# Second experts with all routed weights through DRAM, and another order of all steps, in a six-layer decoder

## The chip, the cores and the metric

The kernel runs on one core of one Trainium2 chip. The metric is the device time of one execution in microseconds (us), the median of several runs. The engines are named as the profile names them: PE is TensorE (matmuls; PEld is its weight load), DVE is VectorE, ACT is ScalarE, POOL is GpSimd, SP is SyncE, which here only issues DMAs.

## What is computed

A decoder of two layers with three parts each is applied to `x` of 2 x 512 x 128 in fp32: a gated recurrence with a convolution, a sparse context attention, a latent attention followed by the first mixture of experts, a selective scan over 16 states, a state-space filter with film modulation, and the second mixture of experts. Each part is added to its input and normalised. The part whose algorithm changes is the last:

```python
logits = xf @ gate_w.T                       # 8 experts
scores = softmax(logits); topw, topi = top_k(scores, 2)
topw = topw / (topw.sum(-1, keepdims=True) + 1e-20)
wdense = zeros((T, 8)).at[arange(T)[:, None], topi].set(topw)
hg = einsum('th,ehi->eti', xf, wg)           # inter = 176
hu = einsum('th,ehi->eti', xf, wu)
eo = einsum('eti,eih->eth', silu(hg) * hu, wd)
y = einsum('te,eth->th', wdense, eo)
shared = silu(xf @ swg) * (xf @ swu) @ swd
return y + shared
```

## The kernel before, in words

The two batch rows are two lanes, a (b = 0) and b (b = 1). Each tile has the 128 features (or 128 hidden units) on the partitions and the 512 tokens in the free axis. A third lane, w, holds what both share: filter kernels, centred weights, loads. Every engine's program is a list of named steps in each lane (`STEPS`, `STEPS_W`), and each step ends with an increment of a semaphore of its engine and lane; `done(engine, lane, name)` gives the increment and `after(engine, lane, name)` the wait for a step of another engine. Within a lane the order is that of the list. How the lanes are interleaved on each engine is written out by hand in `TURNS`: "a8 w1 a5" means eight steps of lane a, one of w, five of a. `TABLES` says before which step of ACT another activation table is loaded. There is no scheduler at run time: a step that waits holds all that stands behind it on its engine.

The second experts are written in `units` for PE, `gates` for ACT and `expert` for DVE, which also serve the first experts (prefix "f" there, "e" here). The hidden units are cut into 14 units of 128: 3 shared (SH1) and 11 routed (RB1 = 8 x 176 / 128). Unit k has a gate product `eg{k}` into the lane's bank 0 (L924), an up product `eu{k}` into bank 1 (L929), SiLU on ACT (`el{k}`), the product of both on DVE (`eu{k}` there), for routed units another product with the routing weight of the unit's experts (`ew{k}`), and a down product `ed{k+1}`, which is summed in bank 3 (L956).

The routing weights come as a 128 x 8 tile for each of four token blocks. DVE splits them into three bf16 parts (`wh1`, `wr1`, `wm1`, `wl1`), PE transposes the parts (`ewt`, four transposes, L914), ACT copies the result (`wt1`), and from that PE makes by a selection matmul the 8 x 512 weights (`ewf`, L938), which ACT copies (`ewc`) for a DMA to DRAM, and the 128 x 512 weights of the routed units 3, 4 and 5 (`ew3` to `ew5`, L945). SP then reads the weights of units 6 to 13 back from DRAM, spread over 128 partitions by a stride of zero, a DMA for each piece of an expert in a unit (13 a lane).

`lno`, `ln5` and `ln6` are normalisations. In the latent attention `mx` are the parts of the row maxima, one matmul and one reduction each; `k2` and `q2` are the products of keys and queries from which POOL (`kk` and so on) makes bf16 parts that go through DRAM into stacked rows. In the scans `by` is the input product (POOL), `aa` the decay (ACT), `sc` the scan, `hc` its product with the output row (both DVE), and `yn` the sum on PE; `dl` and `dx` are the step size and its product with the input. In the state-space part `lni`, `xb`, `fl` belong to normalisation, sparse attention and film modulation.

## Time and profile before

| | before |
|---|---|
| median of three runs | 484.58 us (484.27 to 488.21) |
| span of the profiled execution | 484.9 us |
| PE busy | 413.4 us, 85% |
| DVE busy | 333.5 us, 69% |
| ACT busy | 293.4 us, 61% |
| POOL busy | 125.2 us, 26% |
| chain that ended last | PE 58%, DVE 19%, ACT 12%, issue 5%, POOL 3%, DMA 2% |

The busy share is a mean over stages with different limits, so it says little by itself: the table of windows further down has the same by stretch. A row of a timeline gives the start, the duration, the engine, the source line, the operation, the tiles written and read with their shapes, how many instructions follow on without a gap, and in brackets the idle time ahead of them with what ended it. The span is 0.3 us above the median of the runs.

### The profile page before, as it was taken

To read this page: it belongs to the slowest core of one execution; us is meant where nothing else is said; L and a number is where in the kernel's file an instruction comes from. 1 tells how busy PE (TensorE), PEld (TensorE's weight loads), DVE (VectorE), ACT (ScalarE), POOL (GpSimd) and SP (SyncE) were. 2 spreads that over 40 slices of the span, in tenths; PEclk is the share of its full clock that TensorE was granted. 3 is DMA by queue.
4 is the path that set the end of the run, shared out by engine and by line. 5 is a ranking of instruction groups with operands and counts; after the bars stand their busy time and mean duration, and the time that the engine had idled before them with its cause. 6 is when DMAs were issued, how large, how long until landed. Compare 5 with 4: busy or idle time off the path is not lost.

```text
span 484.9 us, 5925 instructions
## 1 busy us (share of the span) xinstructions
PE 413.4 (85%) x2035; PEld 202.0 (42%) x2035; DVE 333.5 (69%) x616; ACT 293.4 (61%) x508; POOL 125.2 (26%) x129
## 2 busy tenths in 40 slices
PE   5968988888889999999977875557889899999995
PEld 2443533443345554434343221232666544544442
DVE  1386567789969953562799999899977543564454
ACT  4865697526245678889576896456347575652125
POOL 1100000000382029007966667745000200000000
PEclk9999999958789999999997996667989999999999
DMA  8950000564181000005008857979500000501401
GB/s 280 341 153 30 1 2 0 170 90 150 50 191 25 2 4 3 2 15 161 0 18 239 211 168 214 213 206 278 230 0 1 1 0 17 159 1 53 123 0 43
DMA packets 26109, 46.62 MB, mean 96 GB/s; under 512 B 7397, under 2 KB 12742, under 8 KB 24918
## 3 DMA queue, kind: packets, MB, share of 16 engines
q1 hardware_dynamic: 25972, 46.15, 33.6%
q8 instruction: 16, 0.26, 0.3%
q10 hardware_dynamic: 108, 0.10, 0.1%
q14 instruction: 13, 0.11, 0.1%
HBM read 41.13 MB, written 5.01 MB: 95 GB/s over the span
## 4 chain that ended last, share of the span: by engine, by line
PE 58%; DVE 19%; ACT 12%; issue 5%; POOL 3%; DMA 2%; SPq 1%; DVEq 0%; ACTq 0%
ACT AR L1207 7%; DVE AR L1553 7%; PE PS L924 7%; PE PS L956 6%; PE PS L929 5%; PE PS L852 4%; PE PS L838 4%; PE PS L821 3%; ACT L1203 3%; PE PS L688 3%; PE PS L1007 2%; DVE stats L1562 2%; DVE AR L1559 2%; POOL AR L2195 2%; DVE AR L1878 2%
## 5 line engine op out<-in xcount | busy, mean ns | idle before, releaser
L1207 ACT ACTIVATE AR<-PS 128x512 f32<-128x512 f32 (+3 forms) x187 | 98.9, 563 | 103.3 <-PE PS L924 49.5
L1553 DVE TENSOR_TENSOR AR<-PS,AR 128x512 f32<-128x512 f32 (+1 forms) x104 | 69.1, 675 | 49.6 <-PE PS L929 30.4
L2195 POOL TENSOR_TENSOR AR<-AR 128x512 f32<-128x512 f32 (+2 forms) x48 | 52.5, 1101 | 137.3 <-DVE AR L1553 106.7
L1207 ACT ACTIVATE AR<-AR 128x256 f32<-128x256 f32 (+3 forms) x110 | 46.7, 463 | 44.3 <-DVE AR L1553 28.0
L1203 ACT ACT_TABLE_LOAD x42 | 53.9, 1283 | 0.8
L1562 DVE TENSOR_REDUCE stats<-PS 128x1 f32<-128x512 f32 (+4 forms) x88 | 43.6, 521 | 10.3 <-PE PS L762 4.3
L1878 DVE TENSOR_TENSOR_SCAN AR<-PS,AR 128x512 f32<-128x512 f32 x32 | 38.8, 1212 | 1.3 <-ACT PS L1207 0.7
L821 PE MATMUL PS<-RR 97*128 97x512 bf16 (+3 forms) x128 | 34.1, 344 | 4.2 <-DVE stats L1562 3.3
L688 PE MATMUL PS<-AR,W_sq 128*128 128x256 f32 x88 | 27.3, 424 | 10.8 <-ACT AR L1207 6.3
L1553 DVE TENSOR_TENSOR AR<-AR 128x512 f32<-128x512 f32 (+2 forms) x48 | 32.3, 689 | 3.9 <-ACT AR L1207 2.6
L1207 ACT ACTIVATE AR<-PS,W_vec 128x256 f32<-128x256 f32 (+1 forms) x46 | 24.2, 545 | 12.6 <-PE PS L688 4.3
L838 PE MATMUL PS<-RR 100*128 100x512 bf16 (+3 forms) x128 | 29.5, 302 | 2.5 <-ACT AR L1207 2.3
L2281 POOL TENSOR_TENSOR RR<-KL,lags 128x512 f32<-128x512 f32 x24 | 29.4, 1262 | 1.2 <-PE PS L841 1.1
L929 PE MATMUL PS<-x_in,RR 128*128 128x512 f32 x56 | 28.6, 596 | 0.0
L956 PE MATMUL PS<-AR,RR 128*128 128x512 f32 x56 | 28.5, 596 | 0.0
L1207 ACT ACTIVATE PS<-AR,RA 128x512 f32<-128x512 f32 x32 | 21.5, 684 | 11.5 <-DVE AR L1878 7.7
L924 PE MATMUL PS<-x_in,RR 128*128 128x512 f32 x56 | 28.4, 595 | 0.0
L688 PEld LDWEIGHTS PS<-AR,W_sq 128*128 128x128 f32 x88 | 15.9, 201 | 24.9 <-ACT AR L1207 16.2
L824 PE MATMUL PS<-W_bf 128*128 128x256 bf16 (+1 forms) x80 | 22.5, 282 | 0.0
L852 PE MATMUL PS<-AR,Vaug 128*9 128x512 f32 (+3 forms) x256 | 21.8, 434 | 0.0
L841 PE MATMUL PS<-W_bf 128*128 128x256 bf16 (+1 forms) x80 | 20.2, 252 | 0.0
L1710 DVE TENSOR_REDUCE stats<-PS 128x1 f32<-128x384 f32 x32 | 17.5, 548 | 3.5 <-PE PS L824 3.3
(241 smaller groups left out, 712.8 us busy)
## 6 DMA issues: line engine op xcount, KB each, us to landing
AR<-scan SPq DMA_DIRECT2D x64, 256.0 KB, 3.9
RR<-in_ffn SPq DMA_DIRECT2D x1, 2688.0 KB, 11.1
RR<-in_ones SPq DMA_DIRECT2D x2, 832.0 KB
RR<-in_ones SPq DMA_DIRECT2D x2, 784.0 KB
RA<-in_moe SPq DMA_DIRECT2D x1, 1539.5 KB, 6.2
AR<-weights SPq DMA_DIRECT2D x6, 256.0 KB, 4.8
W_mla<-in_mla SPq DMA_DIRECT2D x1, 1504.0 KB, 15.9
W_late<-in_late SPq DMA_DIRECT2D x1, 1076.0 KB, 11.5
```

What stands on the lines that cost most here:

```text
L688: mm(own(b, i)[:, c], w("sq", "ones"), A(b, 1)[:, c], start=True, stop=True)\
L821: mm(ring[:, c:c + n_], Qst[b][0:MROWS, h, 128 * qt:128 * qt + 128], Kst[b][0:MROWS, h, 0:n_], start=(qt, c) == segs[0][1:], stop=False)
L838: mm(ring[:, c:c + n_], Kst[b][0:KROWS, h, 128 * kb:128 * kb + 128], Qst[b][0:KROWS, h, 128 * kb:T], start=(c == 0), stop=False)
L924: mm(own(b, 0), w(group, "g", 128 * k, 128), x, start=True, stop=True)\
L929: mm(own(b, 1), w(group, "u", 128 * k, 128), x, start=True, stop=True)\
L956: mm(own(b, 3), w(group, "d", 128 * j, 128), A(b, 6 + j % 2), start=(j == 0 and base is None), stop=(k == n))\
L1203: nc.scalar.preload_act_table_set(tables[loaded[0]])
L1207: nc.scalar.activation(out_, in_, func, bias=bias, scale=scale).then_inc(*done("act", *step))
L1553: nc.vector.tensor_tensor(out_, a, b_, op).then_inc(*done("dve", *step))
L1562: nc.vector.tensor_reduce(out_, a, X, op).then_inc(*done("dve", *step))
L1878: nc.vector.tensor_tensor_scan(A(b, 14 + i % 2), own(b, 1 + 2 * (i % 2)), scan_row(b, "dx", i), 0.0, ALU.mult, ALU.add).then_inc(*done("dv ...
L2195: nc.gpsimd.tensor_tensor(out_, a, b_, op).then_inc(*done("pool", *step))
```

## The change

It has two parts.

In the second experts, DVE no longer splits the routing weights in bf16 parts: `weight_parts` ends after `wn1`. PE transposes the fp32 weights, four transposes into 8 x 128 each, in a step that has the name `ewf` and stands behind the up product of unit 2 (k == 2), and ACT copies the result in `ewc` behind `el2`. `ewt`, `wt1`, the selection matmuls `ew3` to `ew5` and the load of their selection matrix (`sel1`) are gone. The weights of all 11 routed units come back from DRAM, with 18 DMAs a lane instead of 13. The up product goes in turn into bank 2 and bank 1, and so waits for DVE's product of two units before, not of one.

```diff
+        if p == "e" and k == 2:
+            out += ["ewf"]
...
-                for k in range(FROM1, UB1):
+                for k in range(SH1, UB1):
                     for i, j, e in pieces(k):
                         sp.dma_start(unit_weights(b, k)[i:j, :], over(weights_dram[b][e, :], [j - i, T], 0))\
                             .then_inc(weights_in[b, k], 16)
...
         def unit_weights(b, k):
-            return A(b, 8 + k - FROM1)
+            return A(b, (1, 2, 0, 8, 9, 10, 11, 12, 13, 14, 15)[k - SH1])
+
+        def up_bank(b, p, k):
+            return own(b, (1, 2)[k % 2] if p == "e" else 1)
...
-                        if k:
+                        if p == "e":
+                            if k == 1:
+                                pe.wait_ge(*after("dve", b, "ms"))
+                            elif k == 3:
+                                pe.wait_ge(*after("act", b, "ewc"))
+                            elif k:
+                                pe.wait_ge(*after("dve", b, f"{d}u{k - 2}"))
+                        elif k:
                             pe.wait_ge(*after("dve", b, f"{d}u{k - 1}"))
-                        mm(own(b, 1), w(group, "u", 128 * k, 128), x, start=True, stop=True)\
+                        mm(up_bank(b, p, k), w(group, "u", 128 * k, 128), x, start=True, stop=True)\
                             .then_inc(*done("pe", b, f"{p}u{k}"))
                         yield
...
+                        if p == "e" and k == 2:
+                            pe.wait_ge(*after("dve", b, "eu1"))
+                            pe.wait_ge(*after("dve", b, "wn1"))
+                            for t in range(NT):
+                                last = tr(own(b, 2)[0:E1, 128 * t:128 * t + 128], routing(b, 784 + E1 * t, E1), w("sq", "id"))
+                            last.then_inc(*done("pe", b, "ewf"))
                             yield
...
                 tt(grid(wn, e), grid(we, e), over(wi, [128, NT, e], 2), ALU.mult, (b, f"wn{t}"))
                 yield
+                if t:
+                    return
...
-                tt(m, own(b, 1), A(b, 4 + k % 2), ALU.mult, (b, f"{d}u{k}"))
+                tt(m, up_bank(b, p, k), A(b, 4 + k % 2), ALU.mult, (b, f"{d}u{k}"))
                 yield
                 if k >= shared:
-                    apart = p == "e" and k >= FROM1
+                    apart = p == "e"
```

The second part replaces all of `TURNS` (PE, DVE, ACT, POOL) and `TABLES`, so the interleaving of the lanes changes from the start to the end. There are 42 table loads in both; two at the start are gone and two in the middle are new. The numbers of such a table tell a reader nothing, its rows do. A row below is the line, the operation, the tiles (AR0 and AR1 are those of lane a and lane b, PS is a bank of the accumulator, x4 four of the same in a row). Line numbers shift a little between the kernels: on DVE L1553, L1562, L1710, L1878 of before are L1560, L1569, L1717, L1887 of the changed one; on PE L688, L924, L929, L956 are L686, L922, L934, L963.

DVE in the maxima of the latent attention. The reductions (L1562, L1710) are lane a's, the products with W_mla are lane b's keys (three operations, the last of them being the first of the query) and its query. Before:

```order
L1553 TENSOR_TENSOR AR1<-PS,W_mla 128x512
L1568 CAST parts<-stats 128x4x8
L1553 TENSOR_TENSOR AR1<-PS,W_mla 128x512 x3
L1562 TENSOR_REDUCE stats<-PS 128x1
L1553 TENSOR_TENSOR parts<-stats,parts 128x4x8
L1710 TENSOR_REDUCE stats<-PS 128x1
L1562 TENSOR_REDUCE stats<-PS 128x1
L1562 TENSOR_REDUCE stats<-PS 128x2
L1562 TENSOR_REDUCE stats<-PS 128x1
L1710 TENSOR_REDUCE stats<-PS 128x1
L1562 TENSOR_REDUCE stats<-PS 128x1 x2
```

and in the changed kernel:

```order
L1560 TENSOR_TENSOR AR1<-PS,W_mla 128x512
L1575 CAST parts<-stats 128x4x8
L1560 TENSOR_TENSOR AR1<-PS,W_mla 128x512 x2
L1569 TENSOR_REDUCE stats<-PS 128x1
L1560 TENSOR_TENSOR parts<-stats,parts 128x4x8
L1717 TENSOR_REDUCE stats<-PS 128x1
L1569 TENSOR_REDUCE stats<-PS 128x1
L1569 TENSOR_REDUCE stats<-PS 128x2
L1560 TENSOR_TENSOR AR1<-PS,W_mla 128x512
L1569 TENSOR_REDUCE stats<-PS 128x1
L1717 TENSOR_REDUCE stats<-PS 128x1
```

The last of lane b's products, the query's second, has moved from ahead of five operations of lane a to behind them.

DVE in lane b's scan, when lane a comes out of its own. L1878 is the scan `sc`, the product with AR1 behind it is `hc`; the pair into x_in0 is lane a's normalised output. Before:

```order
L1553 TENSOR_TENSOR AR1<-PS,AR1 128x512
L1553 TENSOR_TENSOR AR0<-PS,x_in0 128x256 x2
L1878 SCALAR_TENSOR_TENSOR AR1<-PS,AR1 128x512
L1553 TENSOR_TENSOR AR1<-PS,AR1 128x512
L1878 SCALAR_TENSOR_TENSOR AR1<-PS,AR1 128x512
L1553 TENSOR_TENSOR x_in0<-PS,AR0 128x256 x2
L1553 TENSOR_TENSOR AR1<-PS,AR1 128x512
L1878 SCALAR_TENSOR_TENSOR AR1<-PS,AR1 128x512
L1553 TENSOR_TENSOR AR1<-PS,AR1 128x512
```

and in the changed kernel:

```order
L1887 SCALAR_TENSOR_TENSOR AR1<-PS,AR1 128x512
L1560 TENSOR_TENSOR AR0<-PS,x_in0 128x256 x2
L1560 TENSOR_TENSOR AR1<-PS,AR1 128x512
L1887 SCALAR_TENSOR_TENSOR AR1<-PS,AR1 128x512
L1560 TENSOR_TENSOR AR1<-PS,AR1 128x512
L1887 SCALAR_TENSOR_TENSOR AR1<-PS,AR1 128x512
L1560 TENSOR_TENSOR AR1<-PS,AR1 128x512
L1887 SCALAR_TENSOR_TENSOR AR1<-PS,AR1 128x512
L1560 TENSOR_TENSOR x_in0<-PS,AR0 128x256 x2
L1560 TENSOR_TENSOR AR1<-PS,AR1 128x512
```

The product and the scan of lane b that stood behind lane a's pair now stand ahead of it.

PE in lane a's second experts, from the down product behind unit 1. L924 is a gate product, L929 an up product, L956 a down product, L688 a sum over features of lane b. Before:

```order
L956 MATMUL PS<-AR0,RR 128x512
L924 MATMUL PS<-x_in0,RR 128x512
L929 MATMUL PS<-x_in0,RR 128x512
L914 MATMUL PS<-W_bf,parts 24x128 x4
L688 MATMUL PS<-AR1,W_sq 128x256
L938 MATMUL PS<-wT0,RR 8x512
L688 MATMUL PS<-AR1,W_sq 128x256
L945 MATMUL PS<-wT0,RR 128x512
L956 MATMUL PS<-AR0,RR 128x512
L924 MATMUL PS<-x_in0,RR 128x512
L929 MATMUL PS<-x_in0,RR 128x512
```

and in the changed kernel, where L941 are the new transposes:

```order
L922 MATMUL PS<-x_in0,RR 128x512
L934 MATMUL PS<-x_in0,RR 128x512
L941 MATMUL PS<-W_sq,stats 8x128 x4
L963 MATMUL PS<-AR0,RR 128x512
L922 MATMUL PS<-x_in0,RR 128x512
L686 MATMUL PS<-AR1,W_sq 128x256
L934 MATMUL PS<-x_in0,RR 128x512
L686 MATMUL PS<-AR1,W_sq 128x256
L963 MATMUL PS<-AR0,RR 128x512
L922 MATMUL PS<-x_in0,RR 128x512
L934 MATMUL PS<-x_in0,RR 128x512
L963 MATMUL PS<-AR0,RR 128x512
```

The bf16 transposes, the selection to 8 rows and those to 128 rows are gone, and the fp32 transposes stand right behind the up product of unit 2, one unit earlier; the last row is the first down product of a routed unit (`ed4`).

## Rows read from the trace of the kernel before

**Rows 1.** Windows: stretch, its length, busy PE, PEld, DVE, ACT, POOL, PEclk, DMA.

```profile
100.00:150.00 50.00, 42.00 (x221) 21.11 (x222) 43.18 (x98) 20.72 (x42) 18.66 (x32) 0.79 0.46 112
150.00:200.00 50.00, 49.71 (x446) 25.23 (x442) 33.27 (x75) 36.59 (x71) 15.48 (x13) 1.00 0.01 2
...
300.00:350.00 50.00, 31.34 (x273) 18.01 (x274) 46.23 (x59) 23.30 (x41) 25.17 (x20) 0.76 0.85 240
...
389.00:478.80 89.80, 89.74 (x236) 40.32 (x234) 45.74 (x98) 42.45 (x71) 0.00 (x0) 1.00 0.17 48
```

**Rows 2.** Timeline of PE in lane a's second experts: start, duration, engine, line, operation.

```profile
406.59 0.39 PE L914 MATMUL PS<-W_bf,parts 128*24 128x128 bf16 x4
406.91 0.70 PE L688 MATMUL PS<-AR,W_sq 128*128 128x256 f32 x2
407.66 0.39 PE L938 MATMUL PS<-wT,RR 96*8 96x512 bf16 x1
408.01 0.70 PE L688 MATMUL PS<-AR,W_sq 128*128 128x256 f32 x2
408.73 0.39 PE L945 MATMUL PS<-wT,RR 96*128 96x512 bf16 x1
408.95 1.02 PE L956 MATMUL PS<-AR,RR 128*128 128x512 f32 x2
409.81 1.02 PE L924 MATMUL PS<-x_in,RR 128*128 128x512 f32 x2
```

**Rows 3.** Timeline of PE at another set of four fp32 transposes.

```profile
366.17 0.72 PE L1044 MATMUL PS<-W_sq,AR 128*128 128x128 f32 x4 [0.44 <-ACT AR L1207]
366.73 1.03 PE L688 MATMUL PS<-AR,W_sq 128*128 128x256 f32 x4
```

**Rows 4.** Timeline of SP's DMA queue, and the landing of the weights' DMAs.

```profile
408.70 0.30 SPq L668 DMA_DIRECT2D weights<-AR  x1
410.22 6.34 SPq L672 DMA_DIRECT2D AR<-weights  x13
...
DMA to landing us min/median/max: 2.9/3.9/5.5
```

**Rows 5.** Timeline of DVE in the start.

```profile
27.96 2.79 DVE L2086 COPY V<-PS 32x512 f32<-32x512 f32 x4 [0.52 <-PE PS L1139]
...
32.58 0.68 DVE L1559 SCALAR_TENSOR_TENSOR AR<-AR 128x512 f32<-128x512 f32 x1
```

**Rows 6.** Timeline of PE in the start.

```profile
35.36 2.90 PE L696 MATMUL PS<-W_sq 128*128 128x512 bf16 x6
38.05 2.25 PE L735 MATMUL PS<-AR,RA 128*128 128x512 f32 x4
```

**Rows 7.** Timeline of DVE in lane a's maxima, the first and last of five operations.

```profile
127.02 0.68 DVE L1562 TENSOR_REDUCE stats<-PS 128x1 f32<-128x512 f32 x1
...
128.89 1.47 DVE L1562 TENSOR_REDUCE stats<-PS 128x1 f32<-128x128 f32 x3
```

**Rows 8.** Timeline of SP's DMA queue at the last stacked load.

```profile
138.34 0.42 SPq L579 DMA_DIRECT2D RR<-draft_q  x1
```

**Rows 9.** DMA issues of 136 to 147 us: KB of each, us to landing.

```profile
RR<-draft_q SPq DMA_DIRECT2D x1, 192.0 KB, 4.9
```

**Rows 10.** Timeline of PE ahead of lane b's first maxima.

```profile
143.77 1.05 PE L852 MATMUL PS<-AR,Vaug 128*9 128x512 f32 x8
144.75 0.39 PE L821 MATMUL PS<-RR 97*128 97x512 bf16 x1
```

**Rows 11.** Timeline of POOL between the scans.

```profile
296.36 1.27 POOL L2195 TENSOR_TENSOR AR<-AR,x_in 128x512 f32<-128x512 f32 x1 [0.63 <-DVE AR L1553]
297.60 1.27 POOL L2195 TENSOR_TENSOR AR<-AR 128x512 f32<-128x512 f32 x1
```

**Rows 12.** Timeline of DVE in lane b's scan.

```profile
315.24 0.76 DVE L1553 TENSOR_TENSOR x_in<-PS,AR 128x256 f32<-128x256 f32 x2 [1.72 <-ACT AR L1207]
```

**Rows 13.** Timeline of PE in lane b's scan.

```profile
328.30 1.94 PE L990 MATMUL PS<-AR,RA 128*32 128x512 f32 x8 [1.34 <-DVE AR L1553]
330.17 4.76 PE L1038 MATMUL PS<-AR,VF 128*128 128x512 f32 x8
```

More of the change, by code:

```diff
@@ L56 @@
 WROWS = 96
-FROM1 = SH1 + 3
 COLS = (("a", slice(0, HT)), ("", slice(HT, T)))
@@ L109, in unit_steps @@
         out += [f"{p}g{k}", f"{p}u{k}"]
-        if k == shared:
-            out += [f"{p}wt"] + ["ewf"] * (p == "e")
-        if k >= shared and (p != "e" or k < FROM1):
+        if p == "e" and k == 2:
+            out += ["ewf"]
+        if p != "e" and k == shared:
+            out += [f"{p}wt"]
+        if p != "e" and k >= shared:
             out += [f"{p}w{k}"]
@@ L190 @@
         "u0", "u1", "u2", "u3", *_ln("lno"), *_ln("ln5"), "rt1",
-        *[x for k in _K for x in [f"el{k}"] + ["wt1", "ewc"] * (k == SH1)], *_ln("ln6")],
+        *[x for k in _K for x in [f"el{k}"] + ["ewc"] * (k == 2)], *_ln("ln6")],
     "dve": [
@@ L336, in build @@
                  ["x0", "x1", "vec", "win", "hawk", "xa0", "sq", "mla", "moe0", "late", "s4d", "dft", "ffn1", "bf", "sel0",
-                  "sel1", "scan", "km", "kr", "tm"]}
+                  "scan", "km", "kr", "tm"]}
         more = {(w, b, n): ctx.enter_context(nc.semaphore(f"more_{w}{b}{n}"))
@@ L351, in build @@
         weights_in = {(b, k): ctx.enter_context(nc.semaphore(f"weights_in{b}_{k}")) for b in range(B)
-                      for k in range(FROM1, UB1)}
+                      for k in range(SH1, UB1)}
         kernel_dram = nc.dram_tensor("kernel_rows", (D, T), F32, kind="Internal").ap()
@@ L371, in build @@
         for g, (d, n) in lay.items():
-            if g == "selA":
+            if g in ("selA", "sel1"):
                 continue
@@ L389, in build @@
                 tiles[g] = RR[:, 0:n]
-            elif g == "sel1":
-                tiles[g] = RR[:, 7456:7456 + n // 2]
             elif g == "s4d":
@@ L664, in _ @@
             load("ffn1", tiles["ffn1"])
-            load("sel1", tiles["sel1"])
             for b in range(B):
@@ L940, in units @@
+                        if p != "e" and k >= shared:
+                            if k == shared:
+                                turn_weights(b, f"{p}wt", wl, 3 * e, 2)
                                 yield
-                                pe.wait_ge(*after("act", b, "ewc"))
-                        elif shared < k and (p != "e" or k < FROM1):
-                            pe.wait_ge(*after("dve", b, f"{d}w{k - 1}"))
-                        if k >= shared and (p != "e" or k < FROM1):
+                                pe.wait_ge(*after("act", b, wt))
+                                pe.wait_ge(loads[sel], 16)
+                            else:
+                                pe.wait_ge(*after("dve", b, f"{d}w{k - 1}"))
@@ L1099, in second_experts @@
                 pe.wait_ge(loads["ffn1"], 16)
-                yield from units(b, UB1, SH1, "ffn1", "sel1", E1, Xin[b][:, :], "e", "el", "e", "wl1", "wt1")
+                yield from units(b, UB1, SH1, "ffn1", None, E1, Xin[b][:, :], "e", "el", "e", None, None)
                 yield from mean_square(b, "ln6")
@@ L1383, in gates @@
                     yield
-                    if k == shared:
+                    if p == "e" and k == 2:
+                        act.wait_ge(*after("pe", b, "ewf"))
+                        f(A(b, 3)[0:E1, :], own(b, 2)[0:E1, :], ACT.Copy, (b, "ewc"))
+                        yield
+                    if p != "e" and k == shared:
                         act.wait_ge(*after("pe", b, f"{p}wt"))
@@ L1387, in gates @@
                         yield
-                        if p == "e":
-                            act.wait_ge(*after("pe", b, "ewf"))
-                            f(A(b, 3)[0:E1, :], own(b, 2)[0:E1, :], ACT.Copy, (b, "ewc"))
-                            yield
             def first_experts(b):
@@ L1486, in second_experts @@
                 yield
-                yield from gates(b, UB1, SH1, "e", "el", "e", "wt1", E1)
+                yield from gates(b, UB1, SH1, "e", "el", "e", None, E1)
                 yield from layernorm(b, "ln6", "dve", "s6", lambda h: A(b, 0))
```

11 lines of the change are left out of this document (2 added, 9 removed), and 49 rows, old and new, of tables (TABLES, TURNS).

## The prediction

> **What bounds the kernel now.** I read the table of windows first: it splits the span into stretches and gives the busy time of each engine in each [rows 1]. The reader is to see that two engines take turns. From 150 to 200 us TensorE (PE) is busy 49.71 of 50.00 us; from 389 to 478.8 us it is busy 89.74 of 89.80, while VectorE (DVE) has work for 45.74 of them. In these two stretches nothing is gained by ending another engine's wait; only taking work from PE, or starting the stretch earlier, counts. From 300 to 350 us DVE is the full one (46.23 of 50.00) and PE waits for it (31.34). From 100 to 150 us neither is full: PE 42.00 and DVE 43.18, at a granted clock of 0.79, which says that part of it ran at 1.2 instead of 2.4 GHz. Then I read the timelines of single engines at the places where the change moves rows: the idle time in brackets ahead of a row says what that engine waited for. The change has two kinds of effect: work taken out of the second experts, which are the stretch of 389 to 478.8, and rows moved everywhere.
>
> **Second experts: what PE loses and gains.** The timeline of PE shows the removed operations of lane a between two neighbours, so that the step from one start to the next is the price: four bf16 transposes 406.91 - 406.59 = 0.32 us, the selection to 8 rows 408.01 - 407.66 = 0.35, one selection to 128 rows 408.95 - 408.73 = 0.22 [rows 2]. There are three of the last kind in a batch, so 0.32 + 0.35 + 3 x 0.22 = 1.33 us go. What is added is four fp32 transposes with 128 columns. The nearest row is another set of four fp32 transposes with 128 columns, at full clock and with work right behind it: 366.73 - 366.17 = 0.56 [rows 3]. The bounds are 0.56 and its whole busy time of 0.72; I take 0.56, since the new ones also stand in a row of matmuls. The saving is 0.77 us a batch (0.61 at the other bound), and since PE has no gaps there it goes to the end in full: **-1.5 us** for both.
>
> One rule speaks against this. The Trainium skill, "FP8 and Floating Point Precision", section "TensorE Precision Notes", says that true fp32 takes four passes through the array. An estimate by that page is 4 x 0.32 = 1.28 for the four transposes, a saving of 0.05 a batch, and a term of -0.1 instead of -1.5. The row is for the same operation and has less than half of that, so the sum goes by the row.
>
> The removed DVE work (four small casts and subtractions a batch) and the removed ACT copy lie in a stretch where DVE is busy 45.74 and ACT 42.45 of 89.80 us [rows 1]: nothing, and if that cover were gone they would give about 1 us each. The alternate bank for the up product removes PE's wait for the product before it; PE had no such wait to lose there, so nothing. The dropped load of `sel1` lands on nobody's path: nothing.
>
> **Second experts: the new wait.** Units 3 to 5 now have their weights from DRAM. The DMA queue's timeline [rows 4] shows the way: the write is issued at 408.70, right after `ewc`, the first broadcast 1.52 later, at 410.22, the 13 broadcasts take 6.34 us to issue (0.49 each), and one lands 2.9 to 5.5 us after its issue. So the weights of unit 3 are there 1.52 + 2.9 = 4.4 us after `ewc` at best and 1.52 + 0.49 + 5.5 = 7.5 at worst (unit 3 has up to two pieces). The operation that waits is `ew3` on DVE, and behind it stand `ed4` on PE and, on DVE, the next products and the other lane's sums. What covers it is how far `ewf` now stands ahead of `ed4`: the order has eight steps of the size 409.81 - 408.95 = 0.86 between them in lane b (6.9 us), and in lane a six of them with two smaller ones (about 6). Needed are 0.6 for the copy `ewc`, 4.7 (near the lower bound, because these are the first broadcasts of an empty queue), and 0.7 for `ew3`: 6.0. So the cover is just enough. Bounds 0 to 2 x 2.8; I take **+0.3**. The remaining units follow two broadcasts apart (1.0 us) and PE takes 2.6 or more for each unit: nothing.
>
> **The start.** On DVE a 128x512 operation of the recurrence's input stood behind four copies to V and their sums; it ran at 32.58 with no idle ahead of it, so it had been ready [rows 5]. It now stands ahead of the copies, and one later set of copies stands behind the last product of the gate. DVE reaches that product 0.6 to 1.1 us earlier. On PE the gate's matmul at 38.05 had six filler matmuls right ahead, from 35.36 [rows 6]; they start from the same DVE work 0.6 earlier, so the gate moves by 0.6 and no more. From there to the context attention PE runs without gaps on the same work. The taken-out table loads at the start lie beside PE's gate matmuls and bring nothing. Bounds 0 to 1.1: **-0.6**.
>
> **The maxima of the latent attention.** Lane b's query product now stands behind five of lane a's reductions, which in before ran from 127.02 to about 129.8 [rows 7]; so it comes 2.7 us later, and its splits on POOL, their DMAs, and the stacked rows behind them. The last of the four stacked loads was issued at 138.34 and a load of its size landed after 4.9 [rows 8, 9], 143.2; so now about 145, with 0.4 back from a POOL row that stands behind. In before PE came to lane b's first maxima at 144.75, after the values' matmul of 143.77 (0.98 us) [rows 10], which now stands behind them. Lane a in return loses a reduction of 0.67 from DVE's path, and the value product from the middle of its maxima (about 1.2 together). Between lane b's rows being in time (-0.7) and PE standing for them (+1.65): **+0.6**.
>
> **From the first scan to the second.** POOL waited 0.63 for lane b's delta at 296.36 and then ran lane a's last input product at 297.60 [rows 11]. In the new order that product fills the idle time, and the kernel rows and lane b's first scan input follow 0.63 earlier; bounds 0 and 1.24 (the product's step): **-0.65**. At 315.24 DVE had waited 1.72 for ACT [rows 12]; two of lane b's scan operations now stand in that gap. Lane a's next reduction is then later by a part of it, and lane a's film matmuls, moved ahead of an output matmul of 1.94 us at 328.30 [rows 13], come earlier only until DVE, which has no room, holds them. Bounds 0 to 1.7: **-0.5**.
>
> **Sum.** 1.5 - 0.3 + 0.6 - 0.6 + 0.65 + 0.5 = 2.35 us. The profiled execution has a span of 484.9, 0.3 above the median of 484.58, so the forecast in terms of the runs is 484.6 - 2.35 = **482.2 us**. A change of this kernel under 1% (4.8 us) is about what a measurement can't tell from none; faster by over 1% is below 479.7, slower above 489.4.
>
> **Rivals.** (1) The moved rows give nothing: each small gain ends at the next wait, of DVE in the scans or of PE at the maxima, and only the work taken out counts, 484.6 - 1.5 = 483.1 (483 to 485). For it speaks that both engines have hardly any idle time in their own stretch [rows 1]. (2) The gains add up in full: 1.5 + 1.1 + 0.7 + 1.24 + 1.7 = 6.2, 478.4. For it speaks that PE-bound stretches hand on a shift undiminished, against it that the upper ends exclude one another on DVE. (3) The four transposes cost four bf16 ones each, a pass of 0.32 four times over: 482.2 + 1.4 = 483.6. Against it stands the row of 0.56. The page named above has this rule. (4) On the other side: `ew3` is not in time. If `ewc` comes as late behind the logits as in before, where the 8-row selection stood two units behind the gate product, or the first broadcast lands near the upper bound (7.5), PE stands at `ed4` for about 3 us in each lane, and DVE with it, which holds the other lane's start: 484.6 - 2.65 + 6 = 488. It decides from the point where `ewc` to `ew3` takes over 5.5 us. For it speaks the row of up to 5.5 us for one broadcast [rows 4], against it that PE works off two lanes there and the order has the transposes one unit earlier.
>
> **How the numbers follow.** The forecast has 0.40 (its own range 480 to 484), (1) 0.20, (2) 0.16, (3) 0.04, (4) 0.20. Faster by over 1% is most of (2) and a part of the forecast below 479.7, together with larger gains where the low clock ends sooner: 0.30. Slower by over 1% is the part of (4) in which both lanes wait over 3.6 us, with other collisions of the order: 0.16. The range of 477.5 to 488.5 leaves out some 2 in 10.
>
> **What would show it.** Right: in the second experts PE stays at 99% and the stretch is 1.2 to 1.8 us shorter; the four transposes take 0.5 to 0.7; DVE's wait for the weights ends before PE asks for `ed4`; DVE's idle 1.72 is gone; lane b's first scan comes 1 us sooner. Wrong: PE rows for the down product with idle time ahead of them put down to DVE, a wait for stacked rows near 143 us of more than 2 us, or a granted clock in 100 to 150 or 300 to 350 us other than 0.79 and 0.76.

## The result and the profile after

The changed kernel is slower by 0.5%: the ratio of its time to that of before is 1.0051, with a 95% interval of 1.0027 to 1.0076. The median of 20 runs is 489.56 us (484.0 to 494.73), that of before in the same comparison 486.06 (20 runs); the ratio makes it about 2.5 us. The ratio leaves out four runs of after that took over 1.5% more than its fastest; the median of the other 16 is 488.95. The forecast was 482.2, 2.35 less than before, in a range up to 488.5. So the sign was wrong, and the median lies outside the range, though the change is within 1%.

| | after |
|---|---|
| span of the profiled execution, its time | 485.7 us, 487.66 us |
| PE busy | 412.9 us, 85% |
| DVE busy | 330.9 us, 68% |
| ACT busy | 292.1 us, 60% |
| POOL busy | 125.9 us, 26% |
| chain that ended last | PE 52%, DVE 19%, ACT 9%, DMA 9%, POOL 6%, issue 4% |

In the chain DMA went from 2% to 9% and POOL from 3% to 6%, PE from 58% to 52%: the end is now reached over waits for transfers. The table of windows of after, with the columns of [rows 1]:

```profile
100.00:150.00 50.00, 42.44 (x218) 19.83 (x218) 42.61 (x95) 21.08 (x42) 17.07 (x27) 0.80 0.44 110
150.00:200.00 50.00, 49.20 (x441) 25.46 (x444) 32.93 (x75) 35.10 (x69) 17.57 (x19) 1.00 0.01 3
300.00:350.00 50.00, 29.77 (x266) 16.54 (x270) 43.19 (x52) 24.40 (x41) 27.60 (x21) 0.76 0.84 225
389.00:478.80 89.80, 88.33 (x234) 41.42 (x234) 46.06 (x95) 42.21 (x73) 0.00 (x0) 1.00 0.26 65
```

DVE, the full engine of the scans, is busy 43.19 of 50 us in 300 to 350 where it was 46.23, and waits for the rest. The stretch of 389 to 478.8 has a little air on PE now, 88.33 busy where it was 89.74. The rest is read by the starts of the same instruction in both traces. The table gives, at places named by their time in before, how much later (+) each kernel is there than before (median of the PE and DVE instructions near it; the last column is the difference of the spans). There is one trace of each kernel, and the first column varies among kernels with the same order by up to 1.4 us, with the landing of the first loads; so steps from column to column count.

| place (us) | 17 | 88 | 112 | 137 | 150 | 241 | 288 | 314 | 385 | end |
|---|---|---|---|---|---|---|---|---|---|---|
| after | -2.3 | -1.4 | +1.2 | -0.3 | 0.0 | +0.4 | +2.3 | +3.6 | +2.6 | +0.8 |
| e1: experts | -0.9 | -0.8 | -0.7 | -1.5 | -1.5 | -1.5 | -1.2 | -2.3 | -2.5 | -3.8 |
| e2: after, POOL step back | -1.5 | -2.1 | 0.0 | -0.3 | +0.4 | +0.7 | +3.0 | +3.2 | +2.2 | +0.2 |
| e3: POOL step alone | -0.9 | -0.8 | -0.8 | -1.6 | -1.6 | -1.6 | -1.5 | +1.2 | -0.4 | -0.4 |
| e4: order up to 245 us | -0.9 | -1.1 | +1.2 | -1.0 | +1.3 | +1.6 | +1.9 | +1.4 | +0.7 | +0.6 |
| e5: order up to 88 us | -2.2 | -1.4 | -1.6 | -2.4 | -0.7 | -0.7 | -0.7 | -1.0 | +0.9 | +0.9 |
| e8: experts, order up to 88 us | -1.9 | -1.0 | -1.1 | -1.8 | -0.2 | -0.2 | -0.1 | -0.4 | +0.1 | -1.1 |
| e9: order 245 to 388 us | -0.5 | +0.5 | +0.4 | -0.4 | +1.2 | +1.2 | +3.5 | +3.6 | +1.8 | +1.7 |
| e10: e8 and fill | -1.0 | -1.4 | -1.5 | -1.3 | -1.2 | -1.2 | -1.4 | -2.0 | -3.5 | -5.2 |
| e11: e1 and fill | -0.5 | -0.3 | -0.3 | -2.4 | -2.3 | -2.3 | -2.8 | -3.7 | -3.2 | -5.0 |
| e12: before and fill | -1.2 | 0.0 | -1.3 | -1.3 | -1.3 | -1.3 | -1.7 | -1.5 | -0.3 | -0.3 |

After loses 2.6 us from 88 to 112, 1.9 from 241 to 288 and 1.3 from 288 to 314, and wins 1.8 behind 385. One at a time, by rows.

**Second experts (gain).** PE's timeline in lane a, which answers to [rows 2, 3]:

```profile
406.51 0.60 PE L941 MATMUL PS<-W_sq,stats 128*8 128x128 f32 x4
406.94 1.02 PE L963 MATMUL PS<-AR,RR 128*128 128x512 f32 x2
```

The four fp32 transposes are there, with a step of 406.94 - 406.51 = 0.43 us; the three selections and the bf16 transposes are gone. The waits of PE and DVE in that stage (us in total, times, longest), and then the landings of the weights' DMAs, answer to [rows 4]:

```profile
PE PS L963 <- DVE AR L1560: 0.8, 1, 0.8
...
DVE AR L1560 <- DMA AR<-weights: 3.1, 2, 2.3
```

```profile
DMA to landing us min/median/max: 3.4/5.1/6.1
```

DVE waits 3.1 us for the weights in both lanes together, but PE stood at a down product only once, for 0.8.

**Lane a's first scan (loss, 241 to 288).** POOL's and DVE's timelines of after; POOL's row of 254.05 is lane a's delta product, those behind it are the inputs of the scans and, on L2290, kernel rows:

```profile
253.89 1.22 DVE L1566 SCALAR_TENSOR_TENSOR RR<-RR 128x1024 f32<-128x1024 f32 x1
...
254.05 2.18 POOL L2204 TENSOR_TENSOR AR<-AR,x_in 128x512 f32<-128x512 f32 x1 [4.95 <-DVE AR L1560]
261.48 1.26 POOL L2204 TENSOR_TENSOR AR<-AR 128x512 f32<-128x512 f32 x1 [5.25 <-DMA AR<-scan]
263.70 1.27 POOL L2204 TENSOR_TENSOR AR<-AR 128x512 f32<-128x512 f32 x1 [0.96 <-DMA AR<-scan]
264.93 2.07 POOL L2290 TENSOR_TENSOR RR<-RR,KL 128x512 f32<-128x512 f32 x2
...
262.85 1.22 DVE L1887 TENSOR_TENSOR_SCAN AR<-PS,AR 128x512 f32<-128x512 f32 x1 [2.64 <-POOL AR L2204]
...
268.33 1.22 DVE L1887 TENSOR_TENSOR_SCAN AR<-PS,AR 128x512 f32<-128x512 f32 x1 [0.77 <-POOL AR L2204]
```

And POOL's of before, at the same steps:

```profile
253.23 1.26 POOL L2195 TENSOR_TENSOR AR<-AR,x_in 128x512 f32<-128x512 f32 x1 [4.17 <-DVE AR L1553]
255.37 2.07 POOL L2281 TENSOR_TENSOR RR<-RR,KL 128x512 f32<-128x512 f32 x2 [0.88 <-ACT RR L1207]
260.06 1.27 POOL L2195 TENSOR_TENSOR AR<-AR 128x512 f32<-128x512 f32 x1 [2.61 <-DMA AR<-scan]
```

In before POOL makes two kernel rows (2.07 us) while the delta rows go through DRAM. In after they stand two inputs later, so POOL does nothing for 5.25 us and then has them between the inputs that DVE asks for. DVE stands 2.64 and 0.77 us for POOL; in before no wait for POOL was ahead of these scans. Two things qualify this. First, the delta product itself took 2.18 us for 1.26: DVE's operation on 128x1024, which the new order puts there, had started 0.16 ahead of it (what such a neighbour does is told with lane b). Second, the first scan is only 0.1 us later than the place at 241 was (262.85 for 262.33, with 0.4 at 241), because DVE had been done earlier, so the 2.64 are hardly a loss. The loss grows scan by scan: 0.5 at the second, where two products of DVE stand ahead instead of one, 0.2 and 0.8 at the third and sixth, where DVE waits 0.77 and 0.69 for inputs behind kernel rows, and 0.3 at the eighth. So the moved kernel rows are some 1.0 of the 1.9.

**Lane b's first scan (loss, 288 to 314).** POOL's, SP's and DVE's timelines of after, which answer to [rows 11]; 299.94 is lane b's delta product, 302.15 the kernel rows, 302.21 the write of the delta rows:

```profile
298.71 1.27 POOL L2204 TENSOR_TENSOR AR<-AR 128x512 f32<-128x512 f32 x1 [0.75 <-DMA AR<-scan]
299.94 2.25 POOL L2204 TENSOR_TENSOR AR<-AR,x_in 128x512 f32<-128x512 f32 x1
302.15 4.93 POOL L2290 TENSOR_TENSOR RR<-RR 128x512 f32<-128x512 f32 x4
307.69 1.28 POOL L2204 TENSOR_TENSOR AR<-AR 128x512 f32<-128x512 f32 x1 [0.60 <-DMA AR<-scan]
...
299.56 1.50 DVE L1560 TENSOR_TENSOR RR<-RR 128x1024 f32<-128x1024 f32 x1
...
302.21 0.33 SPq L635 DMA_DIRECT2D scan<-AR  x1
...
309.07 1.22 DVE L1887 TENSOR_TENSOR_SCAN AR<-PS,AR 128x512 f32<-128x512 f32 x1 [3.69 <-POOL AR L2204]
```

In before the write, the kernel rows and the first scan stood so:

```profile
297.66 0.33 SPq L636 DMA_DIRECT2D scan<-AR  x1
...
298.06 1.89 DVE L1553 TENSOR_TENSOR RR<-RR 128x1024 f32<-128x1024 f32 x1
298.82 5.92 POOL L2281 TENSOR_TENSOR RR<-RR 128x512 f32<-128x512 f32 x4
...
306.07 1.22 DVE L1878 TENSOR_TENSOR_SCAN AR<-PS,AR 128x512 f32<-128x512 f32 x1 [0.56 <-POOL AR L2195]
```

The input product now waits for a DMA, and DVE waits 3.69 us for it. From the write to the use are 307.69 - 302.21 = 5.5 us. In before the same 5.5, if they were as long there, ended at 303.1, while POOL was still at the kernel rows up to 304.70: a cover of 1.6 us, which the move used up.

The long delta product goes with DVE's operation on RR, of 128x1024. In after it starts 0.38 us ahead of the delta product, which takes 2.25 for 1.27; in before it met the first of the four kernel rows (5.92 us together for 4.93), where it did no harm. The traces of all 14 kernels agree: of 532 products that POOL writes to AR in this shape, the 27 that took more than 1.45 us each ran beside a two-input operation of DVE, of 128x512 or more, that touches no PS; the 433 without such a neighbour took at most 1.29. Where the operation of 128x1024 began first and ran on, POOL took longer; where POOL began first, DVE's did (1.89 in before, 1.50 in after).

**The context attention's output (loss, 88 to 112).** A window of after, and then PE's row of its four fp32 matmuls in the timeline:

```profile
107.00:110.00 3.00, 3.00 (x6) 1.32 (x5) 1.27 (x3) 0.00 (x0) 0.00 (x0) 0.53 0.00 0
```

```profile
107.06 3.31 PE L774 MATMUL PS<-AR,V 128*128 128x512 f32 x4
```

The same in before:

```profile
107.00:110.00 3.00, 2.80 (x12) 1.19 (x10) 2.35 (x6) 0.85 (x3) 0.00 (x0) 0.99 0.00 0
```

```profile
107.25 1.93 PE L776 MATMUL PS<-AR,V 128*128 128x512 f32 x4
```

They start at nearly the same time, but the granted clock is 0.53 (1.2 GHz) instead of 0.99 (2.4 GHz) of that stretch, and they take 3.31 instead of 1.93 us, with DVE waiting 2.14 us for them where it waited 0.65. That is 1.4 of the 2.6; the other 1.2 is lost ahead of them, at the same mean clock of the stretch (0.79), and why stays open.

### The profile page after: what moved, and what is told of

Read it like the earlier page. It is cut to its first block, busy times and chain, and to the rows that moved or that the text cites. A ratio compares the mean times of both kernels' runs of the same rounds, so it can differ in the third digit from the quotient of the medians.

```text
span 485.7 us, 5906 instructions
## 1 busy us (share of the span) xinstructions
PE 412.9 (85%) x2025; PEld 199.0 (41%) x2027; DVE 330.9 (68%) x608; ACT 292.1 (60%) x506; POOL 125.9 (26%) x129
## 4 chain that ended last, share of the span: by engine, by line
PE 52%; DVE 19%; ACT 9%; DMA 9%; POOL 6%; issue 4%; SPq 1%; DVEq 0%; ACTq 0%; POOLq 0%
ACT AR L1214 7%; DVE AR L1560 7%; PE PS L963 6%; PE PS L922 6%; PE PS L934 6%; DMA AR<-scan 6%; POOL AR L2204 4%; PE PS L850 3%; PE PS L836 3%; PE PS L819 3%; PE PS L686 3%; DVE AR L1887 3%; PE PS L723 2%; DVE stats L1569 2%; DVE AR L1566 2%
## 5 line engine op out<-in xcount | busy, mean ns | idle before, releaser
L1214 ACT ACTIVATE AR<-PS 128x512 f32<-128x512 f32 (+2 forms) x187 | 98.2, 562 | 90.6 <-PE PS L922 43.1
L1560 DVE TENSOR_TENSOR AR<-PS,AR 128x512 f32<-128x512 f32 (+1 forms) x98 | 65.1, 676 | 45.6 <-PE PS L934 30.1
L1569 DVE TENSOR_REDUCE stats<-PS 128x1 f32<-128x512 f32 (+4 forms) x88 | 43.7, 525 | 7.1 <-PE PS L760 4.9
L1887 DVE TENSOR_TENSOR_SCAN AR<-PS,AR 128x512 f32<-128x512 f32 x32 | 38.9, 1216 | 8.9 <-POOL AR L2204 7.8
L1560 DVE TENSOR_TENSOR AR<-AR 128x512 f32<-128x512 f32 (+2 forms) x54 | 34.9, 664 | 6.5 <-DMA AR<-weights 3.1
L686 PE MATMUL PS<-AR,W_sq 128*128 128x256 f32 x88 | 26.8, 422 | 12.5 <-ACT AR L1214 8.1
L2290 POOL TENSOR_TENSOR RR<-KL,lags 128x512 f32<-128x512 f32 x24 | 29.0, 1246 | 2.9 <-PE PS L839 2.9
L963 PE MATMUL PS<-AR,RR 128*128 128x512 f32 x56 | 28.8, 599 | 0.8 <-DVE AR L1560 0.8
L922 PE MATMUL PS<-x_in,RR 128*128 128x512 f32 x56 | 28.6, 595 | 0.0
L934 PE MATMUL PS<-x_in,RR 128*128 128x512 f32 x56 | 28.3, 592 | 0.0
L686 PEld LDWEIGHTS PS<-AR,W_sq 128*128 128x128 f32 x88 | 16.0, 201 | 27.2 <-ACT AR L1214 18.6
L934 PE MATMUL PS<-AR,RA 128*128 128x512 f32 x32 | 17.5, 628 | 3.6 <-DVE AR L1560 3.6
```

Of the source, the lines that this page charges most:

```text
L686: mm(own(b, i)[:, c], w("sq", "ones"), A(b, 1)[:, c], start=True, stop=True)\
L922: mm(own(b, 0), w(group, "g", 128 * k, 128), x, start=True, stop=True)\
L934: mm(up_bank(b, p, k), w(group, "u", 128 * k, 128), x, start=True, stop=True)\
L963: mm(own(b, 3), w(group, "d", 128 * j, 128), A(b, 6 + j % 2), start=(j == 0 and base is None), stop=(k == n))\
L1214: nc.scalar.activation(out_, in_, func, bias=bias, scale=scale).then_inc(*done("act", *step))
L1560: nc.vector.tensor_tensor(out_, a, b_, op).then_inc(*done("dve", *step))
```

## The experiments

The ratio is that of the times to those of before on the same chip, with its 95% interval; each has 11 or 12 runs. Where an edit is in `TURNS` it is one of order, and the diff shows a row of it, or the steps' names.

**e1, the new second experts alone.** The edit of after, but the order of before elsewhere:

```diff
 changed kernel: units(), STEPS, weights from DRAM for k in range(SH1, UB1)
-TURNS, TABLES of the change
+TURNS, TABLES of before, without the removed steps
```

> The changed second experts with the order of before for every step that both kernels have (the transposes and the copy of their result right behind unit 2's up product and SiLU). Theory A (the new experts save PE work, the new order loses more between the two scans): the stretch of the second experts is 1 to 1.8 us shorter, the whole is 1 to 2 us under before. Rival B (the wait for the weights from DRAM costs what the experts save, the order is neutral): no better than before, and idle time of 1 us or more ahead of ed4 or ew3. Rival C (the trace of the changed kernel differs only by how the loads happened to land): the same as before within 0.2%.

Measured: 0.9956 (0.9928 to 0.9985), -2.1 us. From 385 to the end it wins 1.2 us in its trace, after 1.8. DVE waits 3.0 us for the weights here too. So this half of the change is a gain, and the new order costs some 4.6 us (2.5 + 2.1; 2.8 to 6.4 by the two intervals).

**e2, the POOL step put back in after, and e3, the POOL step alone moved in before.** The order on POOL (e2; e3 is the reverse):

```diff
-        "w13 b3 w1 b3 w38 a3 w1 a2 w1 a1 w1 a11 b1 w1 b16 w1",
+        "w13 b3 w1 b3 w38 a3 w1 a2 w1 a1 w1 a10 b1 a1 w1 b16 w1",
```

> The changed kernel with one step put back on POOL: lane b's delta product stands again ahead of lane a's last input product. Theory A (the later delta product delays the DMA of its rows, and so lane b's first scan, by 3 us): DVE's idle time ahead of lane b's first scan falls from 3.8 to under 1 us, the whole is 2 to 3 us under the changed kernel, which puts it at or below before. Rival B (POOL's product of the kernel rows bounds lane b's start, as I predicted): 0.6 us slower than the changed kernel. Rival C (the wait only moves to the next rows of lane b): the first scan comes 3 us sooner and the end no sooner.

> Before, with that one step alone moved as in the change: lane b's delta product behind lane a's last input product on POOL. Theory A: lane b's first scan 2 to 3 us later with DVE idle ahead of it, and the whole 1.5 to 3 us slower than before. Rival B: 0.6 us faster. Rival C: the first scan later, the end the same.

Measured: e2 1.0007 (0.998 to 1.0034), 2.1 us under after; e3 1.0033 (1.0004 to 1.0063), 1.6 us over before. POOL's timeline of e3:

```profile
296.40 2.24 POOL L2193 TENSOR_TENSOR AR<-AR,x_in 128x512 f32<-128x512 f32 x1
298.60 4.94 POOL L2279 TENSOR_TENSOR RR<-RR 128x512 f32<-128x512 f32 x4
304.16 1.27 POOL L2193 TENSOR_TENSOR AR<-AR 128x512 f32<-128x512 f32 x1 [0.62 <-DMA AR<-scan]
```

In e3 the input product waits for the DMA as in after, and its trace loses 2.7 us from 288 to 314 at an edit of one step, of which 1.6 come back by 385. In e2 that wait is gone, and the step from 288 to 314 is 0.2:

```profile
302.90 4.94 POOL L2288 TENSOR_TENSOR RR<-RR 128x512 f32<-128x512 f32 x4
307.80 2.50 POOL L2202 TENSOR_TENSOR AR<-AR 128x512 f32<-128x512 f32 x2
...
309.18 1.22 DVE L1885 TENSOR_TENSOR_SCAN AR<-PS,AR 128x512 f32<-128x512 f32 x1 [3.05 <-POOL AR L2202]
```

What missed in e2: DVE still waited 3.05 us for POOL ahead of lane b's first scan. There POOL is itself late, by the loss in lane a's scan, and the wait is for its kernel rows, not for the transfer. Both sides agree in the sign of this step's price, 1.6 us (0.2 to 3.1) from e3 and 2.1 (0.4 to 3.9) from after against e2. Its size is less sure: the end of e2's trace is only 0.6 us ahead of after's.

**e4, e5, e6: the new order up to 245 us, only up to 88, only from 88 to 245**, all in before. The first row of DVE, for e4 and e5:

```diff
-        "a1 w2 a1 w1 a6 w2 a1 w9 a3 w2 a3 w1 a1 w1 a1 w2 a3 b2 w4 b3 a1 b1 a1 b1 w1 b1 w1 a12 b1 a1 b1 a1 b3 a1 "
+        "w1 a2 w2 a6 w2 a1 w4 a1 w6 a2 w1 a4 w1 a1 w3 a3 b3 w3 b2 w1 a2 b3 w2 a13 b2 a1 b3 a1 b1 a1 b2 a1 w1 "
```

> Before, with the new order only for the steps that before had done by 245 us (recurrence, context and latent attention, the start of the first experts), and the order and the second experts of before behind that. My prediction has 0 us for this part (0.6 gained at the start, 0.6 lost at the maxima). Theory A (the loss is made between the scans): within 1 us of before. Rival D (the loss is made in the maxima, where the trace of the changed kernel falls back by 2.7 us from 100 to 125 us): 1.5 to 3 us slower than before.

> Before, with the new order only for the steps done by 88 us (the recurrence of both lanes, the first context attention). In the trace of the run with the new order up to 245 us, this part had gained 0.9 us by 60 us. Theory A (the start gains, the latent attention loses): 0.6 to 1.1 us faster than before. Rival E (the gain ends at the next wait, as nothing later can use it): the same as before within 0.3 us.

> Before, with the new order only for the steps done between 88 and 245 us (the latent attention). Theory A: this part alone has the whole loss of the early order, 2 to 3 us slower than before. Rival E: 1 us slower or less, since the start of the new order was part of the loss.

Measured: e4 1.0044 (1.0011 to 1.0078), +2.1 us; e5 0.9974 (0.9946 to 1.0002), -1.25; e6 1.0003 (0.9976 to 1.0031), +0.1. The parts don't add up to the whole. The traces show one reason why: from 137 to 150 us e4 loses 2.2 us and e6 0.6, with the same steps in that stretch. The wait for the stacked rows is not the difference; e4 has 0.64 us of it, after 0.2. The clock differs. PE's timeline of e4, and then the window of the same place:

```profile
143.44 0.59 PE L819 MATMUL PS<-RR 97*128 97x512 bf16 x1 [0.64 <-DMA RR<-draft_q]
...
144.70 1.90 PE L850 MATMUL PS<-AR,Vaug 128*9 128x512 f32 x8
```

```profile
144.50:147.00 2.50, 2.50 (x13) 0.40 (x12) 1.06 (x3) 0.43 (x1) 2.11 (x6) 0.54 1.05 151
```

The eight matmuls that took 1.05 us in before [rows 10] take 1.90 here, at a granted clock of 0.54.

**e7, lane b's query product back ahead of lane a's reductions**, in e4:

```diff
 dve:
+ b:q2
  a:mx4.C
  ...
- b:q2
```

> Before with the new order up to 245 us, but lane b's query product on DVE back ahead of lane a's five reductions, so that lane b's stacked rows land 2 us sooner. Theory F (the late rows make PE wait 0.6 us, and the chip then grants PE 1.2 GHz for 3.5 us from 143.5): that wait and that low stretch are gone, and the whole is 1.5 to 2.5 us faster than with the new order up to 245 us, about the time of before. Rival G (the low stretch comes from PE's pauses in lane a's maxima, from 139 to 142 us): the stretch stays, 0.6 us faster or less.

Measured: 1.003 (1.0001 to 1.0059), 0.7 us under e4, less than the interval. Its trace has no low clock at 143 us, and yet it is no nearer to before: it loses 2.4 us from 88 to 137. So neither late stacked rows nor the low clock behind them is all that e4 lost, and what the rest is stays open.

**e8, the new experts with the new order up to 88 us.** The two parts that were gains:

```diff
 e1
-TURNS of before, steps done by 88 us
+TURNS of the change, steps done by 88 us
```

> The new second experts with the order of before, and the new order only for the steps done by 88 us. If the parts add up: 2.1 us (experts) and 0.6 to 1.1 us (start) under before, 2.7 to 3.2 us in all, ratio 0.993 to 0.9945. Rival E: no better than the new experts with the order of before alone (0.9956).

Measured: 0.9967 (0.9944 to 0.999), -1.6 us, no better than e1. Its trace has the stretch of low clock from 141 to 144.5 us (below) and loses 1.6 there, though no step there was moved.

**e9, the new order from 245 to 388 us, without the POOL step of lane b**, in before:

```diff
-        "w13 b3 w1 b2 w1 b1 w37 a1 w1 a4 w1 a7 w1 a4 b1 a1 w1 b16 w1",
+        "w13 b3 w1 b2 w1 b1 w37 a3 w1 a2 w1 a1 w1 a10 b1 a1 w1 b16 w1",
```

> Before, with the new order only for the steps done between 245 and 388 us (first experts of lane b, both scans, the state-space part), but lane b's delta product left ahead of lane a's last input product. My prediction has -0.5 us for this part without that product. Theory A (the delta product is all that this part loses): 0 to 1 us faster than before. Rival H (the rest of the new scan order loses too, as DVE stands for lane a's normalisation and its film product): 1 us slower or more.

Measured: 1.0027 (0.9996 to 1.0059), +1.3 us; no gain, and a loss not settled by the interval. Its trace loses 2.2 us from 241 to 288, as after (1.9) and e2 (2.3), which share that order; no other kernel loses more than 0.4 there. POOL's and DVE's timelines of e9 have the same rows as after's:

```profile
262.71 1.26 POOL L2194 TENSOR_TENSOR AR<-AR 128x512 f32<-128x512 f32 x1 [5.64 <-DMA AR<-scan]
...
264.07 1.22 DVE L1877 TENSOR_TENSOR_SCAN AR<-PS,AR 128x512 f32<-128x512 f32 x1 [3.04 <-POOL AR L2194]
```

From 314 to 385 it gets 1.9 back. Another 1.6 are lost at 137 to 150, ahead of all that it changes, at low clock again.

**e10, e11, e12: PE kept busy ahead of the stretch that falls to 1.2 GHz**, in e8, in e1 and in before. The edit adds three matmuls whose result nobody reads, in place of PE's wait for lane a's normaliser, behind two waits until the bank that they write is free:

```diff
             def turn_maxima(b, half, i):
+                if b == 0 and half == 1:
+                    pe.wait_ge(*after("dve", 1, "q2"))
+                    pe.wait_ge(*after("act", 1, "lat"))
+                    words = tiles["sq"].bitcast(BF16)
+                    for _ in range(3):
+                        mm(own(1, 0), words[:, 0:128], words[:, 0:T], start=True, stop=True)
                 pe.wait_ge(*after("dve", b, f"nl{half}"))
```

> The run with the new experts and the start of the new order, with three bf16 matmuls of 128 rows and 512 columns into a free bank added on PE ahead of its wait for lane a's second maxima, where it had stood for 0.92 us at 140 and then ran at 1.2 GHz from 141 to 144.5. Theory F (PE's pause there is what brings the low stretch on, and that takes back the gain of the start): the low stretch at 141 is gone, 1 to 1.5 us faster than without them. Rival I (the stretch comes whatever PE does in that pause): the stretch stays, and the time is the same or up to 0.3 us longer.

> The new experts with the order of before, with the same three added matmuls. In the profile of the run without them there was no low stretch near 141 us. Theory F: no change there when the stretch is absent, a gain of up to 1 us in the mean if it is present in some executions: ratio to before 0.993 to 0.9965. Rival I: 0.9956 to 0.9965, no better than without.

> Before with nothing changed but the three added bf16 matmuls on PE ahead of its wait for lane a's second maxima. Theory F (PE's pause near 140 us brings on, in a part of the executions of before too, a stretch at 1.2 GHz that costs 1.5 us): 0.5 to 1.3 us faster than before in the mean, ratio 0.9973 to 0.999, and no low stretch between 140 and 147 us. Rival I (the added matmuls do nothing, the gain of the runs with the new experts had another cause): the same as before, ratio 0.9995 to 1.001.

Measured: e10 0.994 (0.9908 to 0.9971), median 481.67; e11 0.9939 (0.9917 to 0.9961), 482.85; e12 0.9972 (0.9941 to 1.0003), 485.18. e10 and e11, some 3 us under before, beat both kernels of the case. What the added matmuls give is less sure: e10 against e8, e11 against e1 and e12 against before are 0.27%, 0.17% and 0.28% faster, all one way, but each difference is within its interval (0.3 to 0.4%), and the intervals of e11 and e12 reach into what their expectations give for rival I. PE's timeline of e8, and then its window:

```profile
140.93 0.45 PE L857 MATMUL PS<-W_bf,parts 128*24 128x128 bf16 x4 [0.92 <-DVE parts L1560]
...
142.71 1.90 PE L850 MATMUL PS<-AR,Vaug 128*9 128x512 f32 x8
```

```profile
140.50:144.50 4.00, 3.57 (x18) 1.03 (x18) 0.34 (x2) 2.31 (x5) 3.45 (x8) 0.58 1.04 149
```

And of e10, which is e8 with the added matmuls (L860):

```profile
140.92 0.59 PE L860 MATMUL PS<-W_sq 128*128 128x512 bf16 x2
...
142.53 1.05 PE L850 MATMUL PS<-AR,Vaug 128*9 128x512 f32 x8
```

```profile
140.50:144.50 4.00, 3.95 (x30) 1.75 (x32) 1.22 (x5) 3.11 (x6) 3.40 (x8) 1.00 1.06 154
```

In e8 PE is idle for 0.92 us, and then the granted clock is 0.58; in e10 it is at work in that place, and the clock is 1.00. Of the ten kernels without the added matmuls that have an edit, e4, e5, e8 and e9 have low clock somewhere in 140 to 147 us; none of the three with them does. The pause alone does not decide: before has one of 0.82 us at the same place, e1 one of 0.83, and in both the window there has a clock of 1.00. Nor do the traces show that the matmuls decide. e11 and e12 have partners without a low stretch there, and they win nothing on them from 137 to 150 us; e11's lead over e1 is there by 137, ahead of the added matmuls. e10 differs from e8 ahead of them as well: its clock from 137 to 140.5 us is 0.64, e8's 0.90. That the stretch comes and goes by itself from run to run was not tested; it would take several traces of e8.

The clock also goes with the times. Every run records a mean granted clock. Over the 114 runs of before beside the experiments, one and the same program, the span falls by 2.2 us for each 0.01 of clock (correlation -0.65). The means are:

| | before | after | e1 | e8 | e10 | e11 | e12 |
|---|---|---|---|---|---|---|---|
| mean clock | 0.9321 | 0.9286 | 0.9324 | 0.9290 | 0.9359 | 0.9389 | 0.9377 |

After has 0.0035 less than before, which at that slope would be 0.8 us of its 2.5; a correlation doesn't say which of the two is the cause. The added matmuls raise the clock by 0.0056 to 0.0069 (e12 over before, e11 over e1, e10 over e8), 1.2 to 1.5 us at that slope, and the medians fell by 1.1 to 2.9. But a stretch like e8's (0.58 for 4 us of 484) takes only 0.0035 off the mean, so its absence can't be all of the rise, and where the rest of it lies isn't shown.

## Why the prediction was wrong

**"Second experts: what PE loses and gains" (-1.5) and "the new wait" (+0.3): right.** Together -1.2; the traces win 1.8 in after and 1.2 in e1 behind 385 us, and the runs of e1 are 2.1 faster (0.7 to 3.5). The transposes took 0.43 us, even less than the row of 0.56 from which they were priced. Against the four passes of the Trainium skill ("FP8 and Floating Point Precision", "TensorE Precision Notes") and the estimate of 1.28 by it the trace decides, and rival (3) falls. Rival (4) falls as well: `ew3` was late, by up to 2.3 us on DVE, but PE stood for 0.8 once.

**"From the first scan to the second" (-0.65): this step failed, with its sign.** It said that lane b's first input follows 0.63 earlier because POOL's kernel rows bound it. It counted POOL's row and put at nothing, without saying so, the transfer that the moved step issues. The delta product was put behind a product of 1.27 us and itself took 2.25 for 1.27; its write, and the rows that POOL reads back 5.5 us later, came later by more than the cover of 1.6. Both ends of the bounds, 0 and -1.24, lay on the wrong side; measured are +1.6 (e3) and +2.1 (after against e2). The row of the write was in the trace of before, and so was DVE's operation of 128x1024 beside which the delta product now runs; counting what a moved step issues and what it then runs beside would have found both.

**The gap at 315 us and lane a's film (-0.5): not there.** The answers to [rows 12, 13]: the idle time ahead of the row of `x_in` is 1.17 us where it was 1.72, and PE waits 4.96 for DVE ahead of the film's transposes at 328.79:

```profile
320.33 0.76 DVE L1560 TENSOR_TENSOR x_in<-PS,AR 128x256 f32<-128x256 f32 x2 [1.17 <-ACT AR L1214]
...
328.79 1.12 PE L1038 MATMUL PS<-W_sq,AR 128*128 128x128 f32 x4 [4.96 <-DVE AR L1560]
```

e9, which has this order without the POOL step, is 1.3 us slower than before (-0.2 to 2.9), not 0.5 faster. What was overlooked lies in lane a's first scan: the delta product now runs beside DVE's operation of 128x1024, and the kernel rows that filled POOL's wait for the same kind of transfer were moved out of it to where inputs stand behind them. The three kernels with this order lose 1.9 to 2.3 us there and no other does; neither was undone by itself, so their price in the runs stays open.

**"The start" (-0.6): the move came as told, but its gain wasn't kept; the start gained elsewhere.** The rows that answer to [rows 5, 6], DVE and PE of after:

```profile
24.94 0.68 DVE L1566 SCALAR_TENSOR_TENSOR AR<-AR 128x512 f32<-128x512 f32 x1
25.55 2.79 DVE L2095 COPY V<-PS 32x512 f32<-32x512 f32 x4
...
32.61 2.74 PE L694 MATMUL PS<-W_sq 128*128 128x512 bf16 x6
35.14 3.38 PE L733 MATMUL PS<-AR,RA 128*128 128x512 f32 x4
```

The operation stands ahead of the copies, and the gate's matmuls come 2.9 us earlier, 2.3 of them since before 17 us: 0.6, as forecast. But they take 3.38 us instead of 2.25, with part of them at low clock. From 17 to 88 us after is 0.8 later, not 0.6 earlier.

The prediction priced nothing ahead of 17 us, and there the new order gains. In before ACT waits for a load of x_in ahead of other work; in after that work runs first and without it. ACT's timelines of before and of after:

```profile
8.68 0.42 ACT L1207 ACTIVATE AR<-x_in 128x256 f32<-128x256 f32 x1 [1.76 <-DMA x_in<-in_x]
9.00 0.70 ACT L1207 ACTIVATE AR<-AR 128x256 f32<-128x256 f32 x2
...
6.65 0.71 ACT L1214 ACTIVATE AR<-AR 128x256 f32<-128x256 f32 x2
```

At 17 us the seven kernels with the new start are ahead of before by 1.7 us in the mean (0.9 to 2.3), the other six by 0.9 (0.5 to 1.3); at 88 us it is 1.5 (0.9 to 2.3) against 0.4 (1.0 ahead to 0.5 behind). The runs of e5 say -1.25 (-2.6 to 0.1). So the forecast size is near, by a wait that the prediction didn't look at; that is luck.

**"The maxima" (+0.6): about right for what it priced.** From 137 to 241 after loses 0.7 (e2 1.0, e7 0.3, e6 0.9; e4 2.6, with 1.2 GHz in it). The wait for the stacked rows is 0.2 us, as it said that it would come to little. But it priced only that stretch. All five kernels with this order lose 2 to 2.6 us from 88 to 112, in after 1.4 of it by the four matmuls at low clock, and get 0.3 to 2.3 back by 137 or not (e7); of the eight edited kernels with the old order there, none loses more than 0.1. The step took the granted clock as given; it named another one than 0.79 and 0.76 as a sign against it, but the mean of the stretch stayed (0.80 and 0.76): which instructions the low part falls on is what moved.

**The sum's base.** The profiled execution was put 0.3 us above the runs by its span. The time of a run lies 1.8 us above its span in before (1.76 to 1.88), so it took 486.7, and over 20 runs the median of before is 486.06, not that of the three runs shown. The base of 484.6 was 1.5 us too low, which is a part of the miss in us, not in sign: on that base the ratio gives 487.1, inside the range, and slower all the same.

In all: -2.1 for the experts (e1), +2.1 for the order up to 245 us (e4), +1.3 for the scans (e9), +1.6 to 2.1 for the POOL step: +2.9 to 3.4, with an interval of over 1 us to each side on each, where 2.5 were measured; that the sum comes near is no proof of the parts. Rival (1), that moved rows give nothing, was nearest, and still too kind: moved rows cost.

## What to carry to other kernels

Price a moved step by the last thing that it sets off: its write to DRAM, the read back and who uses it, and look which work covers that chain now; kernel rows that "bound" an engine can be the cover of a transfer. Look also at what it then runs beside: a product of POOL next to a large two-input operation of DVE can cost more. When an order is changed on PE for less than 1%, look at which instructions fall in the stretches of 1.2 GHz and not at the mean clock, and repeat the runs, since one program's spans differ by several us with its clock. Where PE stands shortly ahead of a full stretch, a few matmuls that nobody reads are a cheap test, if each kernel is traced more than once.
